# A two-layer GraphSAGE mixture of experts: gathered operands transposed by DMA, and the last stage's order of work changed

**Profile.** The page is one execution under the profiler, slowest core; times in us unless marked ns, Lnnn a source line. Parts: engine busy times, 40 slices in busy tenths (PEclk is TensorE's granted clock), DMA queues, the critical chain, the costliest instruction groups (busy, mean ns, idle before and its releaser), DMA issues.

```text
span 726.8 us, 10805 instructions
## 1 busy us (share of the span) xinstructions
PE 623.0 (86%) x3391; PEld 309.1 (43%) x3391; DVE 424.3 (58%) x947; ACT 312.6 (43%) x604; POOL 203.9 (28%) x191
## 2 busy tenths in 40 slices
PE   2388999999999979992697792999999999999991
PEld 2224444444444546440243341444554555555540
DVE  6998989989874873764384782243432333333330
ACT  3679998979883225431141331142222222222220
POOL 5010100101000530687209500334333334244311
PEclk9999999999999999996889796999999999999996
DMA  7223441513214852354667271423344244343410
GB/s 226 112 90 136 161 158 46 183 60 137 107 60 156 313 60 93 117 196 145 159 176 224 78 276 59 142 80 121 111 138 120 99 138 121 125 140 97 123 60 16
DMA packets 45155, 93.73 MB, mean 129 GB/s; under 512 B 12350, under 2 KB 12862, under 8 KB 45024
## 3 DMA queue, kind: packets, MB, share of 16 engines
q1 hardware_dynamic: 31648, 47.96, 20.9%
q0 software_dynamic: 13440, 44.87, 19.4%
HBM read 64.74 MB, written 32.45 MB: 134 GB/s over the span
## 4 chain that ended last, share of the span: by engine, by line
PE 60%; DVE 13%; DMA 11%; issue 8%; POOL 3%; ACT 3%; DVEq 0%; SPq 0%; ACTq 0%; POOLq 0%
PE ring L1513 12%; PE ring L1290 9%; PE ps_z L1310 9%; PE ps_a L1544 8%; PE ps_a L1524 7%; PE ps_a L1310 4%; DMA wm_dram<-wmx 4%; POOL tab_dram L468 3%; DMA wrow<-wm_dram 2%; PE ring L1408 2%; DVE v L1184 2%; DMA CT_dram<-cts 2%; PE ring L1462 1%; PE ring L1451 1%; ACT W L625 1%
## 5 line engine op out<-in xcount | busy, mean ns | idle before, releaser
L1451 PE MATMUL ring<-W0ab,aT 128*128 128x512 f16 (+1 forms) x360 | 83.6, 396 | 19.5 <-DVE v L1184 19.5
L1513 PE MATMUL ring<-h,csel 128*128 (+1 forms) x414 | 94.6, 383 | 0.0
L992 DVE TENSOR_SCALAR hotA<-iota,col_c 125x480 f16<-125x480 f16 x320 | 87.0, 337 | 0.0
L643 ACT ACTIVATE zt<-iota,nslo_c 125x128 f16<-125x128 f16 x256 | 80.9, 388 | 0.5 <-issue 0.5
L1290 PE MATMUL ring<-hotA,hotB 125*128 125x480 f16 x320 | 75.4, 365 | 5.7 <-DVE hotB L995 3.9
L1310 PE MATMUL ps_z<-Wr,hT 128*128 128x512 f16 (+1 forms) x312 | 74.6, 379 | 0.0
L1232 DVE SCALAR_TENSOR_TENSOR ahl<-ring,tab,ahl 128x512 f16<-128x512 f32 x23 | 17.3, 750 | 91.8 <-ACT ahl L762 91.8
L731 ACT ACTIVATE h<-v 128x512 f16<-128x512 f32 (+1 forms) x40 | 25.1, 628 | 99.6 <-DVE v L1184 96.9
L1544 PE MATMUL ps_a<-W,agT 128*128 x276 | 63.4, 379 | 3.5 <-DVE agT L1239 1.8
L1451 PEld LDWEIGHTS ring<-W0ab,aT 128*128 128x128 f16 (+1 forms) x360 | 37.0, 104 | 65.8 <-DVE v L1184 21.5
L1524 PE MATMUL ps_a<-W,hsel 128*128 x276 | 63.4, 379 | 0.9 <-DVE hsel L1209 0.9
(11 more groups left out here) (235 smaller groups left out, 916.4 us busy)
## 6 DMA issues: line engine op xcount, KB each, us to landing
W<-in_L_gnn_Wl_dram POOLq DMA_DIRECT2D x10, 1024.0 KB, 7.1
R_dram<-Rout SPq DMA_DIRECT2D x36, 256.0 KB
H_dram<-h SPq DMA_DIRECT2D x36, 256.0 KB
W<-in_L_gnn_Wr_dram POOLq DMA_DIRECT2D x6, 1024.0 KB, 9.3
b1r<-in_L_gnn_bl_dram SPq DMA_DIRECT2D x23, 256.0 KB, 3.7
h<-R_dram SPq DMA_DIRECT2D x3, 1280.0 KB, 10.6
h<-R_dram SPq DMA_DIRECT2D x3, 1024.0 KB
CT_dram<-cts SPq DMA_DIRECT2D x9, 320.0 KB, 2.9
```

What stands on the lines that cost most here:

```text
L643: nc.scalar.activation(absB[:, g % 2, c, :], iota16[0:EP, 0:P], ACT.Abs, bias=nslo_c[:, c, g:g + 1]).then_inc(S["absB_ready"], 1)
L992: ins = V.tensor_scalar(hotA[:, u, c, :], iota16[0:EP, :], cols[:, c, gi], None, ALU.is_equal)
L1451: mm = T.matmul(ring[k % SLOTS][0:r, :], aT[:, b, f, t * P:t * P + r], W0(e)[:, a, f, :], start=(f == 0 and n == 0), stop=(f == FC - 1 and ...
L1513: mm = T.matmul(ring[0][:], csel[0:ROWS[s], s, :], hrow(s, b), start=False, stop=(s == NT - 1 and b == 1))
```

**Old kernel.**

- time, median of 3 runs: 724.96 us (724.29 to 730.59)
- the profiled execution: its time, its span: 728.51 us, 726.8 us
- busy: PE, VectorE, ScalarE, GpSimd: 623.0, 424.3, 312.6, 203.9 us (86%, 58%, 43%, 28%)
- TensorE busy between 330 and 460 us (layer 0): 88.53 of 130 us, mean granted clock 0.83
- TensorE busy between 500 and 712 us (last stage): 210.30 of 212 us, mean granted clock 1.00
- one tile of the last stage, from the start of its product of the aggregate to the next tile's: 610.88 - 599.92 = 10.96 us
- gather of count rows, from issue to landing, median: 4.7 us
- store of 320 KB of count columns, from issue to landing, median: 2.9 us

**Task.**

```python
h = jnp.maximum(_layernorm(x, axis=-1), 0.0)
gates = jax.nn.softmax(h @ gate_W + gate_b, axis=-1)
top_v, top_i = jax.lax.top_k(gates, TOP_K)            # TOP_K = 2 of 4 experts
def sage_conv(h, W_l, b_l, W_r):
    aggr = jax.ops.segment_sum(h[src], dst, num_segments=n) * inv_deg
    return aggr @ W_l + b_l + h @ W_r
for e in range(4):
    g = h
    for l in range(2):
        g = jax.nn.relu(sage_conv(g, Wl[e, l], bl[e, l], Wr[e, l]))
    expert_outs.append(g)
out = x + jnp.sum(selected * top_v[:, :, None], axis=1)
```

**Change tried.** The gathered rows `CTg` and `Hg` are transposed by DMA, issued by SyncE, straight from SBUF to SBUF, into two buffers each of `csel` and `hsel`. The 18 TensorE transposes of a tile and the three copies that took them out of PSUM are gone. TensorE transposes the aggregate of tile i, then aggregates tile i+1 into the other of two PSUM banks, and then does both products of tile i. GpSimd gathers for tile i+2 in step i, where it gathered for tile i+3. In layer 0 the points at which the second layer's weights are loaded, measured and scaled are moved, the last weights' scales are made in the last stage, and 20 rather than 10 bias additions come ahead of the scatter of the table. A number of SBUF addresses move with it.

```diff
...
+        csel = [at(f"csel{k}", 187968 + k * 2560, [P, NT, P], F16) for k in range(2)]
+        hsel = [at("hsel0", 193088, [P, 2 * FC, P], F16), hsel1]
...
-        ps_c = (ring[2].ap().bitcast(F16), ring[3].ap().bitcast(F16))
-        ps_h = ps_z[0].ap().bitcast(F16)
+        ps_c = (ring[3].ap().bitcast(F16), ps_z[0].ap().bitcast(F16))
+        ps_g = (ring[0], ring[2])
...
-        R_RUNS = ([(e, t, t + HALF) for e in range(2) for t in (0, HALF)] + [(2, 0, 3), (2, 3, NT)]
-                  + [(3, 0, HALF), (3, HALF, NT)])
+        R_RUNS = [(e, t, t + HALF) for e in range(3) for t in (0, HALF)] + [(3, 0, 2), (3, 2, HALF), (3, HALF, NT)]
...
             load_r(4)
+            load_r(5)
+            load_r(6)
             load_b0(2)
+            load_b0(3)
             for k in range(KT):
                 store_h(k)
-                if k in (8, 19, 36):
-                    spread_out(1 + (8, 19, 36).index(k))
-                if k in (10, 21, 38):
-                    spread_in(1 + (10, 21, 38).index(k))
-                if k == 12:
+                if k in (11, 18, 34):
+                    spread_out(1 + (11, 18, 34).index(k))
+                if k in (13, 20, 36):
+                    spread_in(1 + (13, 20, 36).index(k))
+                if k == 17:
                     sp.wait_ge(S["tab_scat"], 16 * TOP_K * NT)
                     sp.dma_start(tab[:], tab_dram.rearrange("(s p) c -> p s c", p=P)).then_inc(S["tab_in"], 16)
-                if k == 14:
-                    load_b0(3)
-                if k == 15:
+                if k == 21:
                     sp.wait_ge(S["w1_lo"], 2)
-                    for i in range(5, len(R_RUNS)):
-                        load_r(i)
...
+            def load_b1(i):
                 e_i = sp.value_load(eidx[0:1, i:i + 1], min_val=0, max_val=E - 1)
                 if i >= 2:
                     sp.wait_ge(S["z_read"], i - 1)
                 sp.dma_start(b1r[:, i % 2, :], bl[bass.ds(e_i, 1), 1, :].rearrange("a d -> (a d)"
                                                                                    ).partition_broadcast(P)
                              ).then_inc(b1_in[i % 2], 16)
+            def turn_counts(i):
+                sp.wait_ge(ctg_in[i % 2], 16 * (i // 2 + 1))
+                if i >= 2:
+                    sp.wait_ge(S["a_full"], i - 1)
+                sp.dma_start_transpose(csel[i % 2][:], CTg[i % 2][:]).then_inc(csel_in[i % 2], 16)
+            def turn_rows(i):
+                sp.wait_ge(hg_in[i % 2], 16 * (i // 2 + 1))
+                if i >= 2:
+                    sp.wait_ge(S["z_full"], i - 1)
+                sp.dma_start_transpose(hsel[i % 2][:], Hg[i % 2][:]).then_inc(hsel_in[i % 2], 16)
+            sp.wait_ge(S["eidx_ready"], 1)
+            sp.wait_ge(S["rb_ready"], KT)
+            load_b1(0)
+            load_b1(1)
+            for i in range(2):
+                turn_counts(i)
+            for i in range(2):
+                turn_rows(i)
+            for i in range(2, NS):
+                turn_counts(i)
+                turn_rows(i)
+                load_b1(i)
...
+            pool.wait_ge(S["r_full"], KT)
             load_b(0)
...
-                for k in range(NT):
+                for k in range(2 * NT):
                     add_bias(k)
...
-            for s in range(8):
+            for s in range(4):
                 place(s)
             pool.wait_ge(S["wl_lo"], 2)
             load_pair(5)
-            for s in range(8, TOP_K * NT):
+            for s in range(4, NT):
...
             pool.wait_ge(S["w1_lo"], 1)
             load_b(1)
-            for k in range(NT, 2 * NT):
-                add_bias(k)
+            for s in range(NT, TOP_K * NT):
+                place(s)
...
+            pool.wait_ge(S["l0_full"], KT)
             gather_h(1)
             pool.wait_ge(S["out_init"], 16)
             gather_prev(0)
-            pool.wait_ge(S["c_ps"], 1)
-            gather_ct(2)
-            pool.wait_ge(S["h_ps"], 1)
-            gather_h(2)
...
             for i in range(NS):
-                if i + 3 < NS:
-                    pool.wait_ge(S["c_ps"], i + 2)
-                    gather_ct(i + 3)
-                    pool.wait_ge(S["h_ps"], i + 2)
-                    gather_h(i + 3)
+                if i + 2 < NS:
+                    pool.wait_ge(csel_in[i % 2], 16 * (i // 2 + 1))
+                    gather_ct(i + 2)
+                    pool.wait_ge(hsel_in[i % 2], 16 * (i // 2 + 1))
+                    gather_h(i + 2)
...
-                    scale_b0(2 + (4, 18).index(k))
+                if k in (2, 4):
...
+                if k in (0, 17, 24):
+                    w1_high((0, 17, 24).index(k))
...
-                if i >= 1:
-                    relu(i - 1)
                 act.wait_ge(S["a_full"], i + 1)
-                nc.scalar.activation(ahl[:, 0, :], ring[0][:], ACT.Copy, scale=inv_of[:, i:i + 1]
+                nc.scalar.activation(ahl[:, 0, :], ps_g[i % 2][:], ACT.Copy, scale=inv_of[:, i:i + 1]
                                      ).then_inc(S["a_hi"], 1)
-                if i == 1:
-                    act.wait_ge(S["l0_full"], KT)
-                    w1_high(3)
+            aggregate_hi(0)
...
+                    relu(i - 1)
                 if i + 1 < NS:
-                    csel_half0(i + 1)
+                    aggregate_hi(i + 1)
+                if i == 2:
+                    w1_high(3)
...
+                if k in (11, 18, 34):
+                    w1_max(1 + (11, 18, 34).index(k))
+                if k in (17, 24):
+                    w1_scales(1 + (17, 24).index(k))
                 for m in range(2):
-                    if k - m in (1, 14, 25):
-                        w1_low((1, 14, 25).index(k - m), m)
+                    if k - m in (2, 19, 26):
...
-            def csel_half1(i):
...
-            def hsel_out(i):
...
-            csel_half1(0)
-            hsel_out(0)
+            def aggregate_lo(i):
+                dve.wait_ge(S["a_hi"], i + 1)
+                V.scalar_tensor_tensor(out=ahl[:, 1, :], in0=ps_g[i % 2][:], scalar=inv_of[:, i:i + 1],
+                                       in1=ahl[:, 0, :], op0=ALU.mult, op1=ALU.subtract).then_inc(S["a_lo"], 1)
+            aggregate_lo(0)
             for i in range(NS):
                 if i >= 1:
                     z_out(i - 1)
-                dve.wait_ge(S["a_hi"], i + 1)
-                V.scalar_tensor_tensor(out=ahl[:, 1, :], in0=ring[0][:], scalar=inv_of[:, i:i + 1], in1=ahl[:, 0, :],
-                                       op0=ALU.mult, op1=ALU.subtract).then_inc(S["a_lo"], 1)
-                if i >= 1:
-                    add_prev(i - 1)
-                if i in (2, 3):
-                    w1_low(E - 1, i - 2)
                 dve.wait_ge(S["at_ps"], i + 1)
                 V.tensor_copy(agT[:, 1, :, :].rearrange("p c n -> p (c n)"), ps_t[1][:, 0:D]
                               ).then_inc(S["agT_lo"], 1)
+                if i >= 1:
+                    add_prev(i - 1)
                 if i + 1 < NS:
-                    csel_half1(i + 1)
-                    hsel_out(i + 1)
+                    aggregate_lo(i + 1)
+                if i == 1:
+                    w1_scales(E - 1)
+                if i in (3, 4):
+                    w1_low(E - 1, i - 3)
...
-            def count_columns(i):
...
-            def own_rows_T(i):
...
+            def aggregate(i, e_i):
...
+                acc = ps_g[i % 2]
+                cols = csel[i % 2]
+                pe.wait_ge(csel_in[i % 2], 16 * (i // 2 + 1))
+                if i >= 2:
+                    pe.wait_ge(S["a_lo"], i - 1)
                 if i == 0:
                     pe.wait_ge(S["l0_lo"], KT - NT)
-                    pe.wait_ge(S["w1_lo"], E - 1)
-                else:
-                    pe.wait_ge(S["a_lo"], i)
                 if i == SAFE:
                     pe.wait_ge(S["l0_lo"], KT)
-                    pe.wait_ge(S["w1_lo"], E)
...
-                T.matmul(ring[0][:], csel[0:ROWS[0], 0, :], hrow(0, 0), start=True, stop=False)
+                T.matmul(acc[:], cols[0:ROWS[0], 0, :], hrow(0, 0), start=True, stop=False)
...
-                if i == 0:
-                    own_rows_T(0)
-                pe.wait_ge(S["hsel_ready"], i + 1)
+            def own_and_neighbours(i, e_i):
+                def w1(a, m, f):
+                    return W1[:, bass.ds(e_i, 1), a, m, f, :].rearrange("p o d -> p (o d)")
+                pe.wait_ge(hsel_in[i % 2], 16 * (i // 2 + 1))
                 if i >= 2:
                     pe.wait_ge(S["z_read"], i - 1)
+                if i == 0:
+                    pe.wait_ge(S["w1_lo"], E - 1)
+                if i == SAFE:
+                    pe.wait_ge(S["w1_lo"], E)
                 for f in range(FC):
                     for n, (a, b) in enumerate(PAIRS):
-                        T.matmul(ps_a[i % 2][:], hsel[:, b, f, :], w1(a, 1, f), start=(f == 0 and n == 0), stop=False)
```

(121 more changed lines are left out.)

**Effect.** New time over old: 1.079, so slower.

| | before | after |
|---|---|---|
| time, median | 726.73 us (724.29 to 730.59, 4 runs) | 790.98 us (781.01 to 794.44, 4 runs) |
| ratio | | 1.079, 95% interval 1.067 to 1.091: slower |
| profiled execution: time, span | 728.51, 726.8 us | 794.44, 792.7 us |
| first aggregation of the last stage starts | 452.37 us | 448.35 us |
| from there to the end of the span | 274.4 us | 344.4 us |

The ratio compares the four executions before with only the two faster ones after, 788.10 and 781.01 us, since the other two, the profiled one of 794.44 us among them, lie over 1.5% above the fastest and count as slow. By these two the kernel lost some 58 us, by the two medians 64 us. The profile after is thus that of the longest execution, 3.5 us above the median; what follows speaks of differences far larger than that.

The account below looks back on a forecast made before the run. The prediction took TensorE to bound the last stage before the change, and a loop through the gathers to make it wait after. From 725 us it took off 27 us of waits and added 54 us: 752 us, between 715 and 800.

Parts of the forecast that it names:

- a loop over two tiles: Last stage: scatter, gathers, DMA transpose, aggregation and products take 27 us for two tiles, 13.5 us a tile, costing 54 us.
- TensorE's own work for a tile: Last stage: without the 18 transposes TensorE would need 9.96 us a tile, where it needed 10.96 us.
- Scatter to count gather: Last stage, on GpSimd: from the issue of the scatter to that of the count gather pass 5.5 us.
- The DMA transpose: Last stage: turning gathered count rows into columns takes an estimated 3 to 5 us; 8 us would add about 45 us.
- Bias, gate and addition: Last stage: after a tile's products, bias, gate and addition of prev take about 2.7 us.
- the gather: Last stage: the landing of the gathered count rows adds 4.7 us after the gather's issue.
- the aggregation at 4.3 us: Last stage: once the count columns are there, TensorE's aggregation takes 4.3 us, ahead of 5.2 us of products.
- may lower its clock too: Last stage: TensorE idles some 3.5 us in each tile, which may lower its clock; no size was given.
- 27 of 41.8 us of waits in layer 0 recovered: TensorE's waits for VectorE's sums (29.5 us) and first count columns (12.3 us): 27 us of 41.8 come off.
- The way to the other side: Last stage: scatter, gather and transpose under 10 us together keep TensorE fed, giving 676 us; faster by over 1%: chance 0.17.

**Why the prediction had the direction and missed the size.**

The kernel became 64 us slower (726.73 to 790.98 us; 58 us by the two faster executions), where 27 us were forecast (725 to 752 us). The time lies within the range of 715 to 800 us, but the loss is more than twice the forecast. Between the two profiled executions it is 65.9 us. Of the 39 us that the forecast misses there, 23 us are waits in layer 0 that did not go, and 16 us come from the last stage, where a round of the loop was longer than its sum.

**The main cause, and it was forecast.** After the change GpSimd gathers count rows for tile i+2 only once the output of tile i-1 is scattered and `prev` is gathered, and the rows still have to be transposed by DMA before an aggregation that runs a tile earlier. That closes a loop over two tiles, in which TensorE stands still in every second tile. With the gathers issued one tile further ahead and all else of the change kept, the kernel took 717.3 us and not 791.0 us: one tile of lead is worth 73.7 us in this kernel. The shorter lead by itself does not close the loop: the kernel before with it took 731.0 against 726.4 us. The changed kernel without the transposes of count columns took 744.9 us, with 12.5 us a tile: they lengthen the loop, but lead and new order of work close it without them. What the new order does by itself was not run.

**Terms of the loop that held.** TensorE's own work for a tile was put at 9.96 us, and with the lead put back neighbouring aggregations stand as little as 9.95 us apart (466.00 and 475.95 us). Scatter to count gather was put at 5.5 us, and was 623.79 - 618.31 = 5.48 us. The DMA transpose, for which no row gave a price, was put at 3 to 5 us from a store of 320 KB; it lands in 4.0 us by the median (3.4 to 5.5). Bias, gate and addition were put at 2.7 us and took 2.4 us from the last product to the end of the addition (615.08 to 617.50 us); the gather was put at 4.7 us and took 3.84 us.

**The term that failed in the loop: the aggregation at 4.3 us.** The prediction said in words that idle time "may lower its clock too" and then summed with the full clock. In each of the ten rounds with a wait the first product took 0.60 or 0.61 us; in the round from 603.41 us the granted clock was 0.68 (603 to 610 us), and the aggregation took 609.89 - 603.41 = 6.48 us. Another 0.4 us passed between the landing of the columns and the first product, which the sum had at nothing. The other terms were 1.5 us shorter together than forecast, so this round took 28.1 us where the forecast had 27. The mean clock of the stretch from 500 to 712 us fell from 1.00 to 0.86. With that and some rounds of up to 31.8 us (543.18 to 575.02 us), the longest with a DMA transpose of 5.5 us and a scatter of 5.6 us, the aggregations stood 14.42 us apart (458.41 to 761.28 us, 21 tiles). The forecast was 13.5 us. The kernel before has 11.12 us over the same 21 tiles (467.51 to 700.93 us), so the loss was 69.5 us, against 54 us forecast. The Trainium skill, in "TensorE: Matmul & The Clock Gate", Part 1, says that an engine that was idle starts at half rate; the trace agrees: after an 8.07 us wait the first two products start 0.44 us apart (661.27 and 661.71 us) and without a wait 0.22 us (643.09 and 643.31 us).

**The term that failed by more: 27 of 41.8 us of waits in layer 0 recovered.** The prediction gave this number without a working, as if a wait that is taken away leaves nothing behind it. Measured in the changed kernel, they went from 41.8 us (29.5 for VectorE's sums and 12.3 for the first count columns) to 38.9 us (22.2 and 16.7), and the first aggregation starts 4.0 us earlier. The sum is complete: -4.0 us up to the first aggregation and +69.9 us behind it make the 65.9 us between the two spans. The moves in layer 0 alone, put into the kernel before, gave 5.8 us by the medians; in their profiled execution, the fastest of five, the waits were 30.0 us and the first aggregation started 11.6 us earlier. So part of what they win is lost again to the third of the new waits, which came with the DMA transposes. These are the new waits:

- 6.2 us at tile 8: ScalarE has to scale a bias at tile 2, and its load, queued behind three loads of partial sums of 3.0 MB together, landed at 320.5 us, 11.3 us after it was issued.
- 10.5 us at tile 18: GpSimd's 12 bias additions ran back to back for 14.67 us, and one VectorE split of two SBUF operands took 15.05 us beside them. With the additions spaced out that split took 0.68 us ahead of them, and splits beside a single addition 1.09 to 1.19 us, but the weights' trip through DRAM then bound the same stretch, and no more than 1 us reached the first aggregation.
- 16.7 us ahead of the first aggregation: the first DMA transpose stood in SyncE's queue behind the last weights' trip and all 40 stores, and was issued at 442.6 us, though its rows had been gathered by about 426 us. Issued at 428.85 us, in the kernel with the lead put back, it left 8.7 us of wait, and 6.5 us came off the kernel.

**The way to the other side** was put at 676 us, with TensorE always fed. With the lead put back TensorE is nearly so, and the kernel is faster than before by 1.4%, but at 717 us: the 27 us of layer 0 are not there, and at 10.56 us a tile the read-modify-write of the output (scatter, gather of `prev`, addition: 9.98 us in one round, 10.8 us on average) binds in place of TensorE. Scatters and gathers of `prev` make 49% of the chain of waits there, and TensorE's products about 20%.

**What to carry to other kernels.**

When a prefetch is issued by the same engine that waits for a tile's output, write down the loop from a tile's end to the operand it releases and divide by the number of tiles of lead; a DMA step added to the operand makes the loop longer, and a tile taken off the lead divides it by less. Mind the order of work too: an operand that is used a tile earlier has lost lead as well. If the result leaves the matmul engine waiting in each round, sum the loop with the slower clock. When a wait is moved away, look for the wait that stands just behind it in the same queue before its time is counted as won.

**What the runs showed of the hardware.**

- A DMA transpose from SBUF to SBUF of 128 x 1280 float16 values (320 KB), issued by SyncE, kept its queue 1.38 us and landed in 4.0 us by the median (3.4 to 5.5 us); issued among the last stores of layer 0, two at a time, they took 8.7 us. Without the 23 transposes of count columns SyncE's queue had 55,952 packets and not 86,128, so each made 1,312. All transposes raise the packets on the queue of SyncE from 31,648 to 86,128, and with the lead put back the DMA share from 0.38 to 0.74, where gathers of count rows land in 5.3 us. They took 3.9 us in the kernel after at a share of 0.55, and 4.7 us in the kernel before at 0.38.
- A VectorE instruction with two SBUF operands was held for 15.05 us while 12 GpSimd additions followed each other without a gap, and ended 0.55 us after the last of them. Splits beside a single, spaced addition took 1.09 to 1.19 us, and 0.68 us with none. The Trainium skill, in "GPSIMD Engine Reference", 1. Specifications, says that GpSimd shares its SBUF interfaces with VectorE and contends with VectorE instructions that have two SBUF inputs; the trace agrees and adds that one instruction can lose a whole run of additions. Beside the additions between 383 and 406 us of the kernel before, such splits took between 0.87 and 1.42 us and not 15, and beside the eight additions from 396.81 us of the kernel after between 0.88 and 1.77 us, so that being held for the whole run is not the rule, and what decides it was not tried.
- With waits of 5.8 to 10.4 us ahead of every second aggregation the mean granted clock was 0.86 between 500 and 712 us, with waits of up to 4.7 us (no transposes of count columns) 0.92 between 500 and 700 us, and with waits of up to 2.1 us (lead put back) 0.99.
